# Attention and quantised FFN on 8 cores: the place of the w1 loads, of the mask load, and of |w1|'s sums and clips

### Which function is being tuned?

```python
Q, K, V = (proj(W) for W in (Wq, Wk, Wv))          # (B, H, T=512, Dh=16), from x (B, C=256, T)
att = einsum('bhqd,bhkd->bhqk', Q, K) / sqrt(Dh) + b
att = softmax(att * m + (1 - m) * NEG_INF)         # m: the mask over keys
a = einsum('bhqk,bhkd->bhqd', att, V)              # -> (B, 256, 512)
def weight_quant(w):                               # needs mean|w| over the whole of w
    scale = 1.0 / clip(mean(abs(w)), 1e-5)
    return clip(round(w * scale), -1, 1) / scale
def bitlinear158(x, w, b):
    return einsum('bsd,od->bso', act_quant(rms_norm(x)), weight_quant(w)) + b
h = layer_norm(gelu(silu(bitlinear158(a, w1, b1))))   # w1 (2048, 512)
out = x + bitlinear158(h, w2, b2)                     # w2 (512, 2048)
```

### Which lines change?

- The loads of w1's chunks 0 and 1 go from the head of the SyncE queue to behind the first unit's row copies, and head 0's max row goes in front of chunk 3.
- The mask's load goes in front of wq's.
- Of the eight sums of |w1|, four stay ahead of the heads (0 to 3, where it was eight), and 4 to 7 go into slots 0 and 1. The mean of |w1|, the scaling and the clips of w1 go to later slots, and so do the first two sums of |w2|.

```diff
-MEAN_SLOT = 1
-W1_SLOT = (3, 4, 5, 7, 8, 9, 10, 12)
-W2_SLOT = {1: 0, 2: 1}
+MEAN_SLOT = 2
+W1_LATE = {0: (4, 5), 1: (6, 7)}
+W1_SLOT = (4, 5, 6, 8, 9, 10, 12, 13)
+W2_SLOT = {2: 0, 3: 1}
...
                 sp.dma_start(wqkv[:, 1], wk.rearrange("(k p) c -> p k c", p=P)).then_inc(wk_loaded, 16)
+                sp.dma_start(mb[:], mask[0].partition_broadcast(P)).then_inc(mask_loaded, 16)
                 sp.dma_start(wqkv[:, 0], wq.rearrange("(k p) c -> p k c", p=P)).then_inc(wq_loaded, 16)
-                sp.dma_start(mb[:], mask[0].partition_broadcast(P)).then_inc(mask_loaded, 16)
                 sp.dma_start(wqkv[:, 2], wv.rearrange("(k p) c -> p k c", p=P)).then_inc(wv_loaded, 16)
...
-                load_weight(0, 0)
-                load_weight(0, 1)
                 sp.wait_ge(rows_ready, 1)
...
                 load_k(0, 2)
                 sp.wait_ge(q_left_loaded, 16 * POOL_LOADS)
+                load_weight(0, 0)
+                load_weight(0, 1)
                 load_weight(0, 2)
+                move_row(0)
                 load_weight(0, 3)
-                move_row(0)
                 load_weight(1, 0)
                 move_row(1)
...
                 split_qk(0)
-                abs_sum(0, 0)
-                abs_sum(0, 1)
                 value_evac(0)
                 value_evac(1)
                 split_qk(1)
-                for n in range(2, 2 * WCH):
+                for n in range(4):
                     abs_sum(0, n)
...
                     exps(slot, 1)
                     if slot in SUMS_SLOT:
                         sums_evac(SUMS_SLOT.index(slot))
+                    for n in W1_LATE.get(slot, ()):
+                        abs_sum(0, n)
                     if slot in W2_SLOT:
                         abs_sum(1, W2_SLOT[slot])
```

### What does the profiler show before the change?

One profiled execution on the slowest core, in us unless ns is written; L12 is line 12 of the kernel. 1 busy time (PEld: TensorE's weight loads), 2 busy tenths in 40 slices (PEclk: granted clock), 3 DMA queues, 4 the chain that ended last, 5 costly groups with the idle time before them and its releaser, 6 DMA issues.

```text
span 144.5 us, 1963 instructions; the slowest of 8 cores (138.3 to 144.5 us)
## 1 busy us (share of the span) xinstructions
PE 113.1 (78%) x623; PEld 43.2 (30%) x623; DVE 100.5 (70%) x183; ACT 95.4 (66%) x131; POOL 67.6 (47%) x136
## 2 busy tenths in 40 slices
PE   6509999027998678987999999999939909688890
PEld 2104573001232122222332244455222203244450
DVE  5506543219799867885789957993599799789912
ACT  3000439801758979965999898985888599869630
POOL 8960261602223256663846271100899983797000
PEclk9975799965599999999999999999995985699999
DMA  3999999659499997895000000077000000000011
GB/s 81 141 182 211 275 202 187 165 179 306 170 307 156 146 123 122 267 354 203 6 1 1 1 5 1 6 278 308 0 2 0 0 0 0 0 5 0 0 73 73
DMA packets 8509, 16.39 MB, mean 113 GB/s; under 512 B 1284, under 2 KB 4756, under 8 KB 7732
## 3 DMA queue, kind: packets, MB, share of 16 engines
q1 hardware_dynamic: 7972, 15.49, 41.4%
q0 software_dynamic: 240, 0.66, 2.2%
q10 hardware_dynamic: 288, 0.13, 1.5%
HBM read 12.46 MB, written 0.52 MB: 90 GB/s over the span
## 4 chain that ended last, share of the span: by engine, by line
PE 39%; DMA 22%; DVE 13%; SPq 11%; ACT 5%; POOL 4%; issue 3%; DVEq 0%; ACTq 0%; POOLq 0%
DMA mb<-mask 9%; PE sm L321 8%; DMA q_rows<-max_row 7%; PE pv L350 7%; DMA k_rows<-probs 6%; PE st L334 6%; SPq L219 5%; PE st L516 4%; DVE negmax L630 4%; SPq L224 3%; PE misc L350 2%; PE misc L543 2%; DVE probs L787 2%; PE st L412 2%; PE sm L381 2%
## 5 line engine op out<-in xcount | busy, mean ns | idle before, releaser
L630 DVE TENSOR_REDUCE negmax<-sm 128x1 f32<-128x512 f32 x64 | 42.1, 685 | 14.1 <-PE sm L321 12.9
L893 ACT ACTIVATE probs<-st 128x1024 f32<-128x1024 f32 x32 | 32.5, 1024 | 8.1 <-PE st L334 7.4
L321 PE MATMUL sm<-k_rows,q_rows 128*128 128x512 bf16 x64 | 26.6, 424 | 8.9 <-DMA k_rows<-probs 6.4
L1063 POOL TENSOR_SCALAR raw<-raw,wstat 128x512 f32<-128x512 f32 x32 | 24.3, 774 | 8.1 <-DVE wstat L649 8.1
L334 PE MATMUL st<-q_rows,k_rows 128*128 128x512 bf16 x64 | 19.1, 381 | 3.7 <-DMA q_rows<-max_row 3.7
L412 PE MATMUL sm<-zeros 128*128 128x512 bf16 x37 | 14.0, 535 | 4.9 <-ACT probs L958 3.7
L873 ACT ACTIVATE spare<-raw 128x1024 bf16<-128x1024 f32 x11 | 11.5, 1049 | 9.5 <-DMA raw<-w 9.4
L1046 POOL CAST max_parts<-negmax 128x4 bf16<-128x4 f32 x16 | 3.0, 186 | 29.6 <-DVE negmax L630 29.6
L350 PE MATMUL pv<-probs,vone 128*32 128x256 f32 x192 | 14.7, 389 | 0.0
L321 PEld LDWEIGHTS sm<-k_rows,q_rows 128*128 128x128 bf16 x64 | 6.3, 100 | 27.0 <-DVE negmax L630 14.6
L306 PE MATMUL st<-xs,probs 128*128 128x512 f32 x16 | 10.0, 782 | 5.0 <-DMA probs<-wk 5.0
(11 more groups left out here) (158 smaller groups left out, 193.2 us busy)
## 6 DMA issues: line engine op xcount, KB each, us to landing
raw<-w SPq DMA_DIRECT2D x8, 1024.0 KB, 8.1
k_rows<-probs SPq DMA_DIRECT2D x11, 128.0 KB, 5.0
q_rows<-probs SPq DMA_DIRECT2D x8, 128.0 KB, 4.9
q_rows<-ln_g SPq DMA_DIRECT2D x1, 1024.0 KB, 5.4
k_rows<-ln_b SPq DMA_DIRECT2D x1, 1024.0 KB, 7.2
xs<-x SPq DMA_DIRECT2D x1, 512.0 KB, 6.3
q_rows<-probs POOLq DMA_DIRECT2D x4, 128.0 KB, 7.8
out<-raw SPq DMA_DIRECT2D x2, 256.0 KB, 2.0
```

The source lines that it names most:

```text
L321: pe.matmul(sm[:, i % 2], q_rows[:, o, hl, P * i:P * (i + 1)], k_rows[:, o, hl], start=True, stop=True).then_inc(sm_ready, 1)
L630: dve.tensor_reduce(negmax[:, head % 2, i:i + 1], sm[:, i % 2], AX, ALU.max, negate=True).then_inc(sm_read, 1)
L893: act.activation(probs[:, head % (2 * GH), 2 * half:2 * half + 2], st[:, 2 * half:2 * half + 2], ACT.Exp).then_inc(exp_done, 1)
L1063: pool.tensor_scalar(piece(i, n, p), piece(i, n, p), wstat[:, i, 2:3], ROUND, ALU.mult, ALU.add).then_inc(w_scaled[i], 1)
```

### How long did it take before?

| | before |
|---|---|
| median of 3 runs | 146.3 us (145.89 to 146.41) |
| the profiled execution, span of the slowest core | 144.5 us (cores: 138.3 to 144.5) |
| TensorE busy | 113.1 us (78%) |
| VectorE busy | 100.5 us (70%) |
| ScalarE busy | 95.4 us (66%) |
| GpSimd busy | 67.6 us (47%) |
| chain that ended last, by kind | PE 39%, DMA 22%, DVE 13%, SPq 11%, ACT 5% |
| DMA bytes moved | 16.39 MB, mean 113 GB/s |
| w chunks (8 of 1024 KB), median from issue to landing | 8.1 us |

### What was expected?

The prediction took transfers to delay the head loop's start, then a full queue behind head 1. From 146.3 us it took 1.7 us of lead and added 0.4 for ScalarE: 145.0 us, range 142.7 to 147.0.

### Did it help?

The edit cost 3.7% of the run time.

| | before | after |
|---|---|---|
| median | 146.1 us (145.4 to 146.4) | 151.85 us (150.99 to 152.23) |
| ratio | | 1.037, 95% interval 1.030 to 1.044 |
| the profiled execution, span of the slowest core | 144.5 us | 150.3 us (its time 152.2) |
| TensorE / VectorE / ScalarE busy | 113.1 / 100.5 / 95.4 us | 112.9 / 102.4 / 94.7 us |
| chain by kind | PE 39%, DMA 22%, SPq 11% | PE 40%, DMA 23%, DVE 16%, ACT 9%, SPq 2% |

The change makes the kernel 3.7% slower, 5.8 us by the medians. The last row is taken from each core's timeline (the first exponential of that head). Head 1 starts 7.2 us later than before and head 7 6.3 us later: the loss is there before head 7, and what follows keeps it (6.7 us at head 15). The busy times move by 2 us at most, so it is waiting.

What follows compares the result with a forecast made beforehand.

Steps and rivals of the forecast that it cites:

- The copies stand behind two w1 chunks and would land near 25.5 us without them: Before the head loop: taking 2 MB out of the row copies' way lands the last near 25.5 us, not 31.29.
- the whole gain: Head loop start: first scores 5 to 6 us sooner, of which some 1.7 us are left at head 1.
- The mask's place gives some tenths and wq takes them back: Loads before the head loop: the mask ahead of wq may give some tenths more, but later wq takes them back.
- Five chunks of 1.05 MB at 317 GB/s take 16.5 us: SyncE's queue ahead of head 1's max row: chunks run from 25.5 to 42.0 us, row lands at about 42.5.
- A lead or lag at head 1 passes to the end: Behind head 1 the queue is full, so the lead of 1.7 us should pass through to the end.
- ScalarE's part costs 0.4 us: Four |w1| sums move into heads 0 and 1, where ScalarE waits anyway; one clip into busy head 13: 0.4 us back.
- The strongest way to a slower end: w1 chunks start only after the copies, below best rate; head 1's row at 46 us: 148.5 us; slower had chance 0.22.

### Why was the prediction wrong?

The forecast was 145.0 us (142.7 to 147.0), 1.3 us less than the 146.3 us measured before it; measured were 151.85 us against 146.1, 3.7% slower.

**The main cause.** Head 1's key scores need a small max row that goes through the same queue as the 1 MB weight chunks. In the changed kernel five chunks are issued between 28.1 us and that row, where three were before, and it lands at 50.0 us, so that these scores start at 50.06 instead of 44.20. All heads behind it are late by as much: head 7 starts 6.3 us later (mean of 8 cores). The two chunks more are the first 2 MB of w1, which used to land by 26.9 us: from 12 to 20 us the DMA engines moved 238 GB/s before and 92 GB/s after, at busy shares of 0.99 and 0.71. With ScalarE's part alone on the kernel before the ratio was 1.000 (0.995 to 1.004). With head 0's row back in its old place the changed kernel kept all of its loss (1.037), so w1's new place, with the sums and the mask load as changed, is enough for it. Those two were not separated from it in the changed kernel. The time follows the start of head 1's exponentials (mean of 8 cores): 42.2 us before, 43.1 with ScalarE's part alone, 46.9 with head 0's row moved alone (ratio 1.020), 47.4 with w1's two chunks back in front (1.027), 49.4 in the changed kernel (1.037).

**A second cause that overlaps with the first.** Head 0's max row was put in front of w1's chunk 3. SyncE issues in order and must wait for that row, so chunk 3 is issued at 36 to 40 us instead of 28.8 (profiled cores), and it and w2's first chunk stand together in front of head 1's row. Alone on the kernel before this costs 2.0% (1.1 to 2.8%). With w1's two chunks put back in front, or left out altogether, the rest of the change still cost 2.7%, and the engines moved 0 and 4 GB/s in a stretch of 4 us. The intervals of 2.0% and 2.7% overlap; whether the 0.7 points between them are the sums' or the mask's is open. The two do not add up: the row's order costs nothing that can be measured when w1 is behind the copies, since three chunks keep the engines busy until the row is there (the third lands at 39.3 us, and the fourth is issued at 36.7). Each delays the same thing, the moment when the last weight chunk in front of head 1's row is nearly through.

The forecast had head 1's row landing at 42.5 us, and it landed 7.5 us later. Two steps share this: 2.6 us come of the copies, which end later than forecast, and 4.9 us of the five chunks, which take longer. Step by step:

- *The copies stand behind two w1 chunks and would land near 25.5 us without them.* This is the step that failed first, and the whole gain rested on it. They landed at 29.8 us on the profiled core, and so the chunks behind them started at 28.1 and not 25.5. With the 2 MB left out of the kernel before, the first scores started at 30.0 us (mean of 8 cores) instead of 28.6, and the time stayed (1.002, interval 0.996 to 1.007). The row copies have a pace of their own: without w1 in front they move 112 to 123 GB/s at a DMA share of 1.03 to 1.12. In the kernel before, one core had both chunks in by 18.8 us, and its last copy still landed only at 26.3. The forecast read the core where chunk 1 landed latest (26.9 us) and with it the copies (31.3); there 1.5 us at most were to be had.
- *The mask's place gives some tenths and wq takes them back.* It was not tried alone, so it stays open. The first copies were issued at 13.69 us against 16.28, but three of the eight cores of the kernel before, whose mask is behind wq, issued them at 13.7 as well. An earlier issue bought nothing in the changed kernel, as the last copy still landed at 29.8 us.
- *Five chunks of 1.05 MB at 317 GB/s take 16.5 us.* The right term with a wrong size. From the first issue at 28.1 us to the row's landing at 50.0 it took 21.9 us, where the forecast had 17.0 (25.5 to 42.5). The mean of 28 to 44 us was 283 GB/s, by which the five would be through at 46.6. But the fifth landed at 49.7: from 46 to 50 us the engines moved 117 GB/s at a share of 1.12, the pace of the row copies, and SyncE had issued the second unit's copies from 40.0 us on. That these slowed the end of the chunk and the row is read from the trace and was not tried.
- *A lead or lag at head 1 passes to the end.* This held, for a lag: 7.2 us at head 1, 6.3 at head 7, 5.8 us in the time.
- *ScalarE's part costs 0.4 us.* Alone, with the loads in their old order, it cost nothing that could be measured (ratio 1.000, 0.4% at most). Inside the changed kernel its sums do stand in the chain (2.18 us at 54.07); what they cost there was not tried.
- *The strongest way to a slower end.* It named the right mechanism, chunks that start only once the copies are in and a late row at head 1. It put the row at 46 us and the time at 148.5; they were 50.0 and 151.85.

### What carries over to other kernels?

A transfer that lands behind others need not be waiting for them: look at its pace where nothing stands in front of it (here 112 to 123 GB/s with the DMA engines full), and on all cores and not only the slowest, before counting the bytes in front as a gain. A large load moved from an early stretch, where the engines have room, to one where small, urgent transfers share its queue is paid for there. And in an issue queue that works in order, a wait put in front of a load delays that load too: look at what time each issue falls, not only at what stands ahead of what.

### What did the runs show of the hardware?

The SBUF-to-SBUF row copies (128 KB each) ran at 112 to 123 GB/s at a DMA share of 1.03 to 1.12 on the profiled cores, and w1, where it was issued right behind them, at 365 GB/s at a share of 1.00. So the share tells that the engines are taken, not how many bytes move. The Trainium skill, "DMA: Bandwidth & Descriptors", section "Where 436 GB/s comes from", names the fabric's 435 GB/s as what binds SBUF-to-SBUF transfers; here the copies stayed far below it on all eight cores (107 to 112 GB/s from 20 to 28 us in the changed kernel), and the measurement decides. What held them there was not found.

In the kernel before without w1's 2 MB, the first scores start between 29.4 and 30.5 us on all 8 cores; with them they spread from 26.5 to 31.5, and 7 of 8 cores start before 30. Why the copies end sooner on most cores when these carry more bytes was not tried and stays open.
